# Node masks of a four-layer graph network: from mask products on TensorE to masks built on GpSimd, with all queues in a new order

### What does this kernel compute?

```python
h = maximum(layernorm(x), 0); x = x + L0(h, adj)   # attention transition, two hops, relu
h = maximum(layernorm(x), 0); x = x + L1(h, adj)   # masked softmax attention, elu
h = maximum(layernorm(x), 0); x = x + L2(h, adj)   # three graph convolutions
h = maximum(layernorm(x), 0); x = x + L3(h, nodemask, adj, adj)

# L3: 8 heads of 64
dots = einsum('bhid,bhjd->bhij', q, k) * scale
m2 = mask[:, None, :, None] & mask[:, None, None, :]
dots = where(m2, dots, -big)
attn = softmax(dots, axis=-1) * 0.33
adj  = where(m2, adj, 0);  dist = where(m2, adj, big)
attn = attn + 0.33 * adj + 0.33 * exp(-dist)
out  = einsum('bhij,bhjd->bhid', attn, v) @ W_out + b_out
```

### Which lines change?

The four mask products of each pair in the bank of the scores, and the two of f_mask, are gone. GpSimd forms both_in (mask of row times mask of column, 0 or 1) and penalty (0 or 2^127) in float32, and multiplies the bias by both_in, which VectorE did before. The queries are scaled by minus the factor, so the scores stand negated in PSUM; one instruction of VectorE for each head adds the penalty, writes the sum back and takes the minimum of the row, where one reduction over four heads took the maximum before; the exponential takes scale -1. The function s_probs is added but not called. The low halves of g3, wv, wk, wq and wout are subtracted on GpSimd instead of VectorE. The loads come in another order, keep_clock runs 12 products in place of 24, and the queues of all engines and the table of banks are ordered anew. In the diff the rest of the new queues and of the table is left out.

```diff
--- before.py
+++ after.py
-    WARM_UP = 13
+    WARM_UP = 7
     LOADED, HIGH, SPLIT = 16, 17, 18
...
+                sp.dma_start(mask_col_u8[:, :], nodemask.rearrange("g n -> n g"), allow_slow_non_contiguous=True).then_inc(sem["mask_in"], 16)
...
 
+            load_columns()
             load_bias_rows()
+            load_x(1)
             load_wv_t()
-            load_columns()
-            load_x(1)
+            load_weight("k2")
+            load_weight("k1")
+            load_weight("w1")
             load_weight("k0")
-            load_weight("k2")
             load_x(2)
-            load_weight("g3")
-            load_weight("k1")
+            load_adj(1)
+            load_w1_t()
+            load_weight("g1")
             load_x(3)
-            load_w1_t()
             load_adj_t(1)
-            load_weight("g2")
-            load_adj(1)
-            load_weight("g1")
-            load_adj_t(2)
             load_masks()
             load_adj(2)
-            load_weight("w1")
+            load_weight("g3")
+            load_weight("wv")
+            load_weight("wk")
+            load_x(4)
+            load_weight("wq")
...
 
             def masks(n):
-                again(gp, "MASK2", n, 2)
-                again(gp, "dots3", n, 2)
-                gp.wait_ge(sem["mask_in"], 16)
-                m = mask_u8[:, (n - 1) * G:n * G, :]
-                gp.tensor_scalar(mrow[n % 2][:, :, :], m, pick[:, 0:1], pick[:, 1:2], ALU.mult, ALU.add)
-                gp.tensor_scalar(mrow0[n % 2][:, :, :], m, ident[:, 0:1], None, ALU.mult)
-                gp.tensor_scalar(mbig[n % 2][:, :, :], m, pick[:, 2:3], pick[:, 3:4], ALU.mult, ALU.add).then_inc(sem["mrow"], 1)
+
+                for q in range(4):
+                    again(gp, f"row_max{q}", n, 2)
+                if n == 1:
+                    gp.wait_ge(sem["mask_in"], 32)
+                    gp.tensor_scalar(mask_col[:, :], mask_col_u8[:, :], 1.0, None, ALU.mult).then_inc(sem["mask_col"], 1)
+                    gp.wait_ge(sem["mask_col"], 1)
+                for g in range(G):
+                    i = (n - 1) * G + g
+                    last = gp.tensor_scalar(both_in[n % 2][:, g, :], mask_u8[:, i, :], mask_col[:, i:i + 1], None, ALU.mult)
+                last.then_inc(sem["both_in"], 1)
+                gp.wait_ge(*upto("both_in", n))
+                gp.tensor_scalar(penalty[n % 2][:, :, :], both_in[n % 2][:, :, :], -BIG, BIG, ALU.mult, ALU.add).then_inc(sem["penalty"], 1)
+
+            def bias(n):
+                for q in range(4):
+                    again(gp, f"attn_T{q}", n, 2)
+                gp.wait_ge(*upto("bias_sum", n))
+                gp.wait_ge(*upto("both_in", n))
+                gp.tensor_tensor(bias_T[n % 2][:, :, :], exp_adj[:, :, :], both_in[n % 2][:, :, :], ALU.mult).then_inc(sem["bias_T"], 1)
 
             def x2_bias(n):
                 again(gp, "x3", n, 2)
@@ -401,107 +414,114 @@
             gp.wait_ge(sem["const_set"], 2)
             gp.affine_select(out=ident[:, :], in_=ident[:, :], compare_op=ALU.not_equal, fill=1.0,
                              base=0, pattern=[[-1, P]], channel_multiplier=1).then_inc(sem["const_set"], 1)
-            gp.wait_ge(sem["const_set"], 3)
-            gp.tensor_tensor(pick[:, 0:2], ident[:, 0:DH:DH // 2], ident[:, DH:P:DH // 2], ALU.add).then_inc(sem["const_set"], 1)
-            gp.wait_ge(sem["const_set"], 4)
-            gp.tensor_scalar(pick[:, 2:3], pick[:, 0:1], BIG, None, ALU.mult)
-            gp.tensor_scalar(pick[:, 3:4], pick[:, 1:2], -BIG, None, ALU.mult).then_inc(sem["const_set"], 1)
-            gp.wait_ge(sem["const_set"], 5)
             power(0, 1)
             power(0, 2)
+            distance(1)
             power(0, 3)
-            distance(1)
             masks(1)
+            low_part("g3", D)
+            power(1, 1)
+            low_part("wv", INNER)
+            low_part("wk", INNER)
+            power(0, 4)
+            low_part("wq", INNER)
+            power(1, 2)
+            low_part("wout", D)
+            power(0, 5)
...
                 act.wait_ge(*upto("Q", n))
                 for b in range(2):
-                    last = act.activation(qT[:, 2 * b:2 * b + 2, :, :], bank_of("Q", n, b), ACT.Copy, scale=SCALE)
+                    last = act.activation(qT[:, 2 * b:2 * b + 2, :, :], bank_of("Q", n, b), ACT.Copy, scale=-SCALE)
                 last.then_inc(sem["q"], 1)
 
             def s_k_01(n):
@@ -678,7 +698,7 @@
                 act.wait_ge(*upto(f"row_max{q}", n))
                 for i in range(HALF):
                     e = act.activation(half(exps, q)[:, i, :], bank(f"dots{q}", n)[:, i * N:(i + 1) * N], ACT.Exp,
-                                       bias=half(row_max, q)[:, i:i + 1], accum_out=half(sum_exps, q)[:, i:i + 1])
+                                       bias=half(row_max, q)[:, i:i + 1], scale=-1.0, accum_out=half(sum_exps, q)[:, i:i + 1])
                 e.then_inc(sem[f"exps{q}"], 1)
 
             def s_ot(g, n):
...
+            high_part("k2", D)
             attention0_hi()
+            f_h0(1)
+            high_part("k1", D)
...
-            def f_bias_T(n):
-                for q in range(4):
-                    again(dve, f"attn_T{q}", n, 2)
-                dve.wait_ge(*upto("MASK2", n))
-                dve.wait_ge(*upto("bias_sum", n))
-                dve.tensor_tensor(bias_T[n % 2][:, :, :], exp_adj[:, :, :], bank("MASK2", n)[:, 0:G * N].rearrange("p (g n) -> p g n", g=G),
-                                  ALU.mult).then_inc(sem["bias_T"], 1)
-
...
             def s_max(q, n):
+
+                dve.wait_ge(*upto("penalty", n))
                 dve.wait_ge(*upto(f"dots{q}", n))
-                dve.tensor_reduce(half(row_max, q), bank(f"dots{q}", n).rearrange("p (h n) -> p h n", n=N),
-                                  AX.X, ALU.max, negate=True).then_inc(sem[f"row_max{q}"], 1)
+                for i in range(HALF):
+                    scores = bank(f"dots{q}", n)[:, i * N:(i + 1) * N]
+                    last = dve.tensor_tensor_reduce(out=scores, in0=penalty[n % 2][:, q // 2, :], in1=scores, scale=1.0, scalar=CAP,
+                                                    op0=ALU.add, op1=ALU.min, accum_out=half(row_max, q)[:, i:i + 1])
+                last.then_inc(sem[f"row_max{q}"], 1)
 
             def s_rsum(q, n):
                 dve.wait_ge(*upto(f"exps{q}", n))
                 dve.reciprocal(half(inv_exps, q), half(sum_exps, q)).then_inc(sem[f"inv_exps{q}"], 1)
+
+            def s_probs(q, n):
+                dve.wait_ge(*upto(f"inv_exps{q}", n))
+                for i in range(HALF):
+                    last = dve.tensor_scalar(half(exps, q)[:, i, :], half(exps, q)[:, i, :], half(inv_exps, q)[:, i:i + 1], None, ALU.mult)
+                last.then_inc(sem[f"attn{q}"], 1)
 
             def s_at(q, n):
...
 
+            f_stats0(1)
             biases()
-            f_stats0(1)
+            f_apply0(1)
             attention_bias()
             attention0_lo()
+            low_part("k2", D)
+            f_h0_lo(1)
+            low_part("k1", D)
+            low_part("w1", D)
             low_part("k0", D)
-            f_apply0(1)
-            low_part("k2", D)
             f_stats0(2)
-            f_h0_lo(1)
-            low_part("g3", D)
+            f_transition(1)
             f_apply0(2)
-            low_part("k1", D)
+            attention1_lo()
+            low_part("g1", D)
             f_stats0(3)
             f_h0_lo(2)
-            f_apply0(3)
             f_cap(1)
-            f_transition(1)
-            attention1_lo()
-            low_part("g2", D)
-            f_h0_lo(3)
-            low_part("g1", D)
-            low_part("w1", D)
             f_hops(1)
...
-            def f_mask(n, /, **after):
-                free(after)
-                pe.wait_ge(*upto("mrow", n))
-                for g in range(G):
-                    last = mm(bank("MASK2", n)[:, g * N:(g + 1) * N], mrow0[n % 2][:, g, :], mrow0[n % 2][:, g, :])
-                last.then_inc(sem["MASK2"], 1)
-
             def support(layer, tile, w, n):
                 high, low = ys[layer]
                 return [as_stationary(bank(tile, n)[:, g * D:(g + 1) * D], g, by_pair(high), by_pair(low), w) for g in range(G)]
@@ -1844,16 +1847,13 @@
             def s_dots(g, n, /, **after):
                 free(after)
                 if g == 0:
-                    pe.wait_ge(*upto("mrow", n))
                     pe.wait_ge(*upto("q", n))
                     pe.wait_ge(*upto("k_01", n))
                     pe.wait_ge(*upto("k_23", n))
                 halves = [(bank(f"dots{2 * g + odd}", n), slice(odd * DH, (odd + 1) * DH)) for odd in range(2)]
-                for o, rows in halves:
-                    mm(o, mrow[n % 2][rows, g, :], mbig[n % 2][rows, g, :].unsqueeze(1).broadcast_to([DH, HALF, N]), stop=False)
                 for hp in range(HP):
                     for odd, (o, rows) in enumerate(halves):
```

(288 more changed lines are left out.)

1131 lines of the change are left out of this document (454 added, 677 removed), and 51 rows, old and new, of the table BANK.

### What does the profiler show before the change?

The page is one execution under the profiler, slowest core; times in us unless marked ns, Lnnn a source line. Parts: engine busy times, 40 slices in busy tenths (PEclk is TensorE's granted clock), DMA queues, the critical chain, the costliest instruction groups (busy, mean ns, idle before and its releaser), DMA issues.

```text
span 314.9 us, 7152 instructions; the slowest of 8 cores (311.9 to 314.9 us)
## 1 busy us (share of the span) xinstructions
PE 302.8 (96%) x2482; PEld 273.4 (87%) x2482; DVE 222.9 (71%) x657; ACT 193.3 (61%) x630; POOL 103.8 (33%) x124
## 2 busy tenths in 40 slices
PE   8999698999899999999999999999999999999995
PEld 3599587999799899988999999898988999899894
DVE  0786989999999678568955685658567666744762
ACT  1355667686675596828757556674577795328561
POOL 2152421313422161335211730344045345123250
PEclk9599999999999999999999999999999999999999
DMA  4954711111100000010000100001010000010002
GB/s 122 286 160 99 187 53 20 33 50 34 34 2 19 2 1 2 1 53 0 2 19 1 35 1 19 0 2 35 1 35 1 2 1 2 33 35 2 2 1 68
DMA packets 12829, 11.48 MB, mean 36 GB/s; under 512 B 885, under 2 KB 11898, under 8 KB 12794
## 3 DMA queue, kind: packets, MB, share of 16 engines
q1 hardware_dynamic: 12794, 11.03, 12.6%
HBM read 8.93 MB, written 2.10 MB: 35 GB/s over the span
## 4 chain that ended last, share of the span: by engine, by line
PE 65%; DVE 17%; issue 8%; ACT 5%; POOL 3%; DVEq 0%; POOLq 0%; ACTq 0%
PE ps L1551 58%; PE ps L1864 4%; DVE stats L959 3%; POOL rstd L365 2%; PE ps L1565 2%; DVE y_lo L1131 2%; ACT area_a L680 1%; DVE hn L972 1%; DVE veps L967 1%; DVE mv L964 1%; DVE edge L1040 1%; DVE h_lo L983 1%; POOL x_biased L390 1%; DVE x L1140 1%; DVE row_max L1163 1%
## 5 line engine op out<-in xcount | busy, mean ns | idle before, releaser
L365 POOL TENSOR_TENSOR rstd<-veps,expo 128x2 f32<-128x2 f32 x32 | 25.3, 791 | 99.2 <-DVE veps L967 99.0
L680 ACT ACTIVATE area_a<-ps,row_max 128x128 f32<-128x128 f32 x128 | 45.9, 417 | 7.6 <-DVE row_max L1163 7.6
L394 POOL TENSOR_TENSOR area_a<-area_a,inv_exps 128x512 f32<-128x512 f32 x32 | 32.9, 1040 | 40.4 <-DVE inv_exps L1168 40.3
L680 ACT ACTIVATION_READ_ACCUMULATOR area_a<-ps,row_max 128x1 f32 x128 | 32.9, 257 | 0.0
L1174 DVE TENSOR_TENSOR area_b<-ps,bias_T 128x512 f32<-128x512 f32 x32 | 21.5, 687 | 9.7 <-PE ps L1864 9.2
L1163 DVE TENSOR_REDUCE row_max<-ps 128x4 f32<-128x512 f32 x32 | 20.9, 680 | 8.5 <-PE ps L1551 8.5
L1551 PE MATMUL ps<-k_lo,h_hi 128*128 128x256 f32 (+1 forms) x96 | 26.8, 290 | 0.0
L1551 PE MATMUL ps<-k_hi,h_hi 128*128 128x256 f32 (+1 forms) x96 | 26.1, 282 | 0.0
L1551 PE MATMUL ps<-k_hi,h_lo 128*128 128x256 f32 (+1 forms) x96 | 24.6, 300 | 0.0
L959 DVE BATCH_NORM_STATS2 stats<-x 128x6 f32<-128x256 f32 x64 | 23.8, 414 | 0.2
L625 ACT ACTIVATE y_hi<-ps,cols 128x256 fp32r<-128x256 f32 x32 | 13.7, 491 | 12.4 <-PE ps L1551 12.4
(11 more groups left out here) (173 smaller groups left out, 935.1 us busy)
## 6 DMA issues: line engine op xcount, KB each, us to landing
x<-x SPq DMA_DIRECT2D x8, 256.0 KB, 3.9
out_x<-x SPq DMA_DIRECT2D x8, 256.0 KB, 2.6
area_a<-l_wqkv SPq DMA_DIRECT2D x3, 512.0 KB, 5.9
adj_ji<-adj_t SPq DMA_DIRECT2D x8, 128.0 KB, 2.5
adj_ij<-adj SPq DMA_DIRECT2D x8, 128.0 KB, 4.1
area_b<-l_wk SPq DMA_DIRECT2D x3, 256.0 KB, 6.4
area_c<-l_w SPq DMA_DIRECT2D x2, 256.0 KB, 7.1
area_c<-l_wout SPq DMA_DIRECT2D x1, 512.0 KB, 7.8
```

What stands on the lines that cost most here:

```text
L365: gp.tensor_tensor(rstd[k][n % 2][:, :], veps[k][n % 2][:, :], expo[:, :], ALU.pow).then_inc(sem[f"rstd{k}"], 1)
L394: gp.tensor_tensor(half(exps, q), half(exps, q), half(inv_exps, q).unsqueeze(2).broadcast_to([P, HALF, N]), ALU.mult)\
L680: e = act.activation(half(exps, q)[:, i, :], bank(f"dots{q}", n)[:, i * N:(i + 1) * N], ACT.Exp, bias=half(row_max, q)[:, i:i + 1], accum_ ...
```

### What were the times without the change?

| | before |
|---|---|
| time, median of 3 runs (lowest to highest) | 316.27 us (316.25 to 316.47) |
| the profiled execution's own time | 316.62 us |
| its span on the slowest core | 314.9 us |
| PE busy | 302.8 us, 96% |
| PE weight loads busy | 273.4 us, 87% |
| DVE busy | 222.9 us, 71% |
| ACT busy | 193.3 us, 61% |
| POOL busy | 103.8 us, 33% |
| moved by DMA | 11.48 MB |

### What did the forecast say?

TensorE was taken to bound the kernel, VectorE only in its first third. Start 316.3, less 4.6 (masks), 3 (start) and 1 (VectorE relief), plus 1 (maxima): 308.7, about 308.5 us, range 303 to 314.

### Faster or slower?

Slower: a run takes 1.9% more time than it did.

The changed kernel took 322.23 us (median of 4 runs, 321.61 to 323.41) against 316.26 us for the kernel before, measured beside it: a ratio of 1.0194 (95% interval 1.0182 to 1.0207). It is 6.0 us slower, where 308.5 us had been forecast.

The account below looks back on a forecast made before the run.

Parts of the forecast that it names:

- the work which VectorE gives away shows as a gain: First third, where VectorE is the limit: of the work it gives away, perhaps 1 us shows as a gain.
- an earlier start wins 3 us: Kernel start: with x loaded ahead of the weights and its statistics first on VectorE, real work begins about 3 us earlier.
- That TensorE bounds the kernel, and VectorE only in its first third: Whole kernel: TensorE is busy 302.8 of 314.9 us; VectorE limits only the first third, busy 38.1 of 40 us.
- 4.6 us of mask products leave the path: Mask products on TensorE: 0.23 us per graph, 3.7 us for 16, plus 0.9 us for f_mask, together 4.6 us saved.
- the 0.9 us that the prediction estimated for the 16 small mask products: Products of f_mask on TensorE, with a quarter of the columns: estimated at 0.9 us for all.
- The 1 us set against it for the maxima: Softmax: maxima add at least 14 us on VectorE, each softmax comes at least 0.45 us later; 1 us allowed for TensorE stalls.
- The rival named in the prediction: Dearer maxima and longer GpSimd queue starve TensorE: 14 us in full against 8.6 us won, 322 us; chance of slower 0.09.

### Why was the prediction wrong?

The main cause of the slowdown is the move of the low halves of five weights from VectorE to GpSimd. That move alone, put into the kernel before, took it from 316.2 to 321.8 us; undone in the changed kernel, it took 322.2 down to 318.7 us. The second cause is the maximum taken head by head: one reduction in its place took the changed kernel to 319.7 us. With both undone it took 317.0 us, against 316.3 us before. So two steps of the forecast failed: that the work which VectorE gives away shows as a gain, and that an earlier start wins 3 us.

1. **That TensorE bounds the kernel, and VectorE only in its first third, was right**, and it is why the first cause weighs so much. It acts at 25 to 46 us, where TensorE often has to wait for VectorE's next result.

2. **The step that failed: of the work that VectorE gives away "perhaps 1 us shows", as a gain.** It cost 3.5 us. VectorE saves 0.7 us for g3 and 1.2 us for each of the larger weights, but the step left out what GpSimd does to VectorE meanwhile. GpSimd needs 1.3 us for g3 and 2.3 to 2.4 us for each of the larger ones, and VectorE's operations of a tensor with one or two scalars in SBUF (TENSOR_SCALAR) wait until it is done: one of 0.17 us took 2.22 us and ended 0.02 us after GpSimd's subtraction. The Trainium skill, page "SBUF — State Buffer", section "SBUF: two separate sides", calls the port pair that the two engines share an exclusive lock that whoever starts first holds for its whole instruction, and names as the VectorE instructions that need it those in a two-port mode or with two inputs in SBUF. The trace agrees in those ends, and in that batch statistics, with one input, were not held up (0.75 us beside GpSimd's subtraction of wq). The held-up steps were the last or the third from last before TensorE's transposes, so TensorE stood for 4.0 and 2.8 us where before its waits for this step were 2.0 us in all. GpSimd's queue is a second way to lose: with the move made in the kernel before, the longest stop of TensorE (3.18 us) came because a tile for the attention bias stood behind the subtraction of wk in that queue.

3. **What the prediction left out altogether is the clock.** After the stops of 4.0 and 2.8 us TensorE's granted clock went from 1.0 to 0.5 (2.4 to 1.2 GHz), for some 3.5 us each time. Before, it stayed at 1.0 in this stretch, though TensorE was busy for only 0.89 us of 36 to 38 us. With 25 unused products in the two stops, and nothing else changed, the clock stayed at 1.0 and the kernel took 317.9 us: 4.4 us less, more than the two stretches at half clock explain (they cost some 3.5 us together, half of their length). This gain overlaps with that of the low halves, as both concern the same stops; they can't be added. That the low halves cause the lower clock only in part is also seen: with them on VectorE again, TensorE still waited 4.5 us for normalised activations and 3.9 us for the transition, and the mean clock in 20 to 60 us was again 0.91.

4. **That 4.6 us of mask products leave the path was mis-sized.** The 0.23 us between the start of the mask pair and of the scores' products was taken for its cost. The scores that follow it run faster, however: mask and scores of a graph took 1.21 us before (250.20 to 251.41 us), scores alone 1.09 us after (257.97 to 259.06 us). That is 0.12 us for each graph, 1.9 us for 16, not 3.7. With the 0.9 us that the prediction estimated for the 16 small mask products, which no run measured by themselves, the term is 2.8 us. It fits that with both causes undone the kernel was about 2 us faster than before from 100 us to its end.

5. **The 1 us set against it for the maxima was too small.** One head of the new maximum takes 0.25 us when they follow each other, so four take 1.0 us against 0.68 us; VectorE gained 10.9 us of work, not 14. But they cost 2.5 us of the time, not 1. This takes back nearly all of the 2.8 us of the mask products, which is why the pace after 100 us is the same, 0.119 us for each product that is no mask product, in both kernels. With one reduction in the changed kernel the pace was 0.118 us.

6. **The second step that failed: that real work begins about 3 us earlier, and that this wins 3 us.** The first half came true. On the profiled cores the first transpose starts at 10.50 us instead of 13.08, the first product of weights at 12.38 instead of 14.92. By the terms above (3.5 and 2.5 us lost, 2.8 us won, 6.0 us slower in all) what is left for the start and the new order is a loss of about 3 us: an estimate, and the largest miss of the sum. The trace of the kernel with both causes undone shows where it lies: in 20 to 60 us TensorE did 211 products against 254 before (mask products left out), at a mean clock of 0.87 against 1.00. On this core VectorE stood for 3.09 us at the subtraction of g3, which is ahead of a normalisation in its queue there and whose load comes later in the new order. The other cores hardly wait for that load, but they too do fewer products in this stretch, 222 to 235. Which part of the new order makes the loss stays open; no run took the order of queues or loads apart. The loss also falls unevenly on the cores, and the time is that of the slowest. In the ten runs with both undone the middle of all core spans was 313.0 us against 314.1 before, yet they ran from 308.9 to 315.7 us, against 311.7 to 314.9 before.

7. **The rival named in the prediction** put 322 us on the maxima and GpSimd's longer queue starving TensorE. The number came out by luck, the reason only in part: the maxima have 2.5 us of the loss. They weigh more in the old order: there the mask part alone made 332.6 us, 16.4 us more than before. Each of two remedies took about half away, four mask buffers instead of two (324.6 us) and one reduction (324.6 us). GpSimd's queue stood for 34.6 us at the masks of a pair until the maxima of the pair two before it were done, with the powers and probabilities of other pairs behind it. Whether the two remedies together remove all of it wasn't tried. In the changed kernel, with its new order, GpSimd stands for 14.7 us at the same place, and the whole change costs 6.0 us. So the new order seems to spare the mask part most of its cost; no run shows which move does it.

### What carries over to other kernels?

Before work is moved from VectorE to GpSimd, look at which VectorE instructions run beside it, and at what stands behind it in GpSimd's queue: here GpSimd's long subtractions held up VectorE's short scalar operations until they ended, so relief in busy time was a loss in the chain. Look at all cores, too: the time is that of the slowest, and here a load that came late on one core was part of what made it so. Where TensorE must stand for some microseconds, price the clock as well as the stop, and see whether unused products in the stop are cheaper. The distance from a removed instruction's start to the next one's start is not its cost; compare the whole group with and without it.

### What did the runs show of the hardware that was not expected?

A pair of bf16 mask products of 512 columns side by side delayed the end of the group that they open by 0.12 us only (1.21 against 1.09 us), though the next product starts 0.23 us after them. The instruction that reads VectorE's accumulator took 141 ns on average after the additions and minima in PSUM, and 82 ns after the multiplications and sums that give the row sums of the transition. And 15 and 10 unused products in stops of TensorE made a kernel 4.4 us faster. In the profiled execution of the kernel before, one of the eight cores kept the clock at 1.00 in the first 20 us and had a span of 311.9 us; the other seven had a mean clock of 0.83 or 0.91 there and spans of 313.8 to 314.9 us. What made it differ is not shown.
